# Order of work in a TensorE-bound attention and FFN kernel: weight splits, layer-norm tiles and the tail

**Profile.** The page is one execution under the profiler, slowest core; times in us unless marked ns, Lnnn a source line. Parts: engine busy times, 40 slices in busy tenths (PEclk is TensorE's granted clock), DMA queues, the critical chain, the costliest instruction groups (busy, mean ns, idle before and its releaser), DMA issues.

```text
span 1243.2 us, 20680 instructions
## 1 busy us (share of the span) xinstructions
PE 1226.4 (99%) x5880; PEld 1028.2 (83%) x5880; DVE 711.8 (57%) x1638; ACT 749.9 (60%) x2169; POOL 578.9 (47%) x512
## 2 busy tenths in 40 slices
PE   9999999999999999999999999999999999999998
PEld 7778888888888888888888888888888888888877
DVE  7776554545545545555555555555545455567677
ACT  5776556666655565666556656655566666556543
POOL 4532646336452656326453556336463364334223
PEclk9999999999999999999999999999999999999999
DMA  6553545445444445444443454435454454523203
GB/s 203 176 164 111 170 138 165 144 136 176 148 156 135 148 147 172 148 135 152 153 162 116 163 166 152 158 120 169 137 166 143 135 177 142 187 85 116 81 26 136
DMA packets 209563, 180.72 MB, mean 145 GB/s; under 512 B 12096, under 2 KB 162368, under 8 KB 209536
## 3 DMA queue, kind: packets, MB, share of 16 engines
q1 hardware_dynamic: 205504, 167.55, 41.1%
q0 software_dynamic: 4032, 12.85, 3.4%
HBM read 101.45 MB, written 78.91 MB: 145 GB/s over the span
## 4 chain that ended last, share of the span: by engine, by line
PE 83%; issue 6%; POOL 6%; DVE 2%; ACT 2%; DMA 1%; POOLq 0%; SPq 0%; DVEq 0%
PE ps L1535 81%; POOL wo_lo L593 1%; POOL ring L634 1%; POOL vT L642 1%; PE ps L1560 1%; POOL wo_hi L591 1%; PE ps L1664 0%; PE ps L1570 0%; DMA prob<-turned_s 0%; POOL raw L602 0%; DMA turned_s<-prob 0%; POOL selected L759 0%; DMA acc<-in_L_attn_hidden_states 0%; ACT vT L833 0%; ACT dist L863 0%
## 5 line engine op out<-in xcount | busy, mean ns | idle before, releaser
L1535 PE MATMUL ps<-xnT,wqkv_hi 128*128 (+2 forms) x1560 | 479.8, 389 | 0.0
L634 POOL TENSOR_TENSOR ring<-ring_whole,pT_hi 128x512 fp32r<-128x512 f32 x189 | 244.3, 1295 | 392.7 <-ACT pT_hi L824 391.4
L1535 PEld LDWEIGHTS ps<-xnT,wqkv_hi 128*128 128x128 f32 x1560 | 290.0, 188 | 58.2
L1535 PE MATMUL ps<-xnT,wqkv_lo 128*128 (+1 forms) x780 | 302.7, 388 | 0.0
L833 ACT ACTIVATE prob<-prob,negmax 128x256 f32<-128x256 f32 (+1 forms) x384 | 176.7, 462 | 151.0 <-DVE negmax L1188 120.0
L1535 PE MATMUL ps<-wo_hi,oT_hi 128*128 128x512 f32 x512 | 200.1, 391 | 0.8 <-DVE oT_lo L1159 0.8
L1535 PE MATMUL ps<-wo_lo,oT_hi 128*128 128x512 f32 x512 | 199.6, 390 | 0.0
L1535 PE MATMUL ps<-wo_hi,oT_lo 128*128 128x512 f32 x512 | 199.2, 389 | 0.0
L824 ACT ACTIVATE pT_hi<-ring_whole 128x512 fp32r<-128x512 f32 x189 | 117.9, 624 | 119.6 <-DMA ring_whole<-turned 65.0
L1165 DVE TENSOR_TENSOR acc<-ps,acc 128x512 f32 (+1 forms) x128 | 88.4, 690 | 154.5 <-PE ps L1535 154.5
L846 ACT ACTIVATE prob<-prob,rinv 128x256 f32<-128x256 f32 (+1 forms) x384 | 150.1, 463 | 37.7 <-DVE rinv L1194 37.7
(11 more groups left out here) (159 smaller groups left out, 1739.6 us busy)
## 6 DMA issues: line engine op xcount, KB each, us to landing
turned<-ring_whole SPq DMA_DIRECT2D x189, 256.0 KB, 2.1
ring_whole<-turned SPq DMA_DIRECT2D x189, 256.0 KB, 2.9
turned_v<-vT SPq DMA_DIRECT2D x32, 256.0 KB, 2.0
turned_s<-prob SPq DMA_DIRECT2D x32, 256.0 KB, 2.1
prob<-turned_s SPq DMA_DIRECT2D x32, 256.0 KB, 2.8
turned_s<-vT SPq DMA_DIRECT2D x32, 256.0 KB, 2.0
vT<-turned_s SPq DMA_DIRECT2D x32, 256.0 KB, 3.8
vT<-turned_v SPq DMA_DIRECT2D x31, 256.0 KB, 2.7
```

The costliest lines, as they stand in the source:

```text
L634: pool.tensor_tensor(ring_slot(c), whole_slot(c), pT_hi[:, c % 2, :].bitcast(F32), ALU.subtract).then_inc(pT_lo_done, 1)
L1535: ins = pe.matmul(dst, l, r, start=start and m == 0, stop=stop and m == n - 1)
```

**Timings so far.**

| | before |
|---|---|
| median of 3 runs | 1247.01 us (1245.76 to 1247.64) |
| profiled execution: its own time | 1244.83 us |
| its span | 1243.2 us |
| TensorE matmul busy | 1226.4 us (99%) |
| VectorE / ScalarE / GpSimd busy | 711.8 / 749.9 / 578.9 us |
| granted TensorE clock | 1.00 |
| TensorE not busy, 0 to 120 us | 5.6 us |
| 1140 to 1180 / 1180 to 1200 us | 1.3 / 1.3 us |
| 1200 to 1230 / 1230 to 1243.2 us | 0.9 / 4.0 us |

**Task.**

```python
def block(x):                       # x: 8 x 256 x 512, fp32; 32 heads, 8 key/value heads, D = 128
    h = layernorm(x)
    qkv = h @ w_qkv
    scores = q @ k.T * D ** -0.5    # per head, four query heads share one k and v
    bias = -slope[head] * sqrt(max(i - j, 0)), -inf where j > i
    x = x + (softmax(scores + bias) @ v) @ w_o
    y = layernorm(x)
    hits = softmax(y @ centroids.T / 0.1) > 0.01          # 64 clusters
    dense = y @ weight.T + ffn_bias
    return x + where(any(hits, clusters) and any(hits, rows)[assignments], dense, 0)
```

**Patch.** GpSimd's first unit of a group: low part 0 comes behind the first output-weight split as before, then the sum of the scores and low part 1 ahead of the second split, and parts 2 and 3 ahead of splits 2 and 3. Layer norms in units 2, 30 and 31 treat tile 0 at step 4, tiles 1 and 2 at step 5, and tile 3 after the first tile of the output projection, where before it was two at step 4 and two at step 5. In unit 31 VectorE adds the bias to scores 0 and 1 ahead of `cluster_hits`. In the tail, `dense(1, 3)` is cut in two around `apply_v(u, 1)`, GpSimd takes low parts 0 and 1 ahead of the scores' sum, and part 2 after `with_bias(1, 2)`; the last unit's transfers are issued in another order.

```diff
--- before.py
+++ after.py
@@ -307,6 +307,12 @@
         def is_second(u):
             return isinstance(u, int) and u == 1
 
+        def ln_tiles_at(u, i):
+
+            if u < 2:
+                return {4: (0, 1), 5: (2, 3)}.get(i, ())
+            return {4: (0,), 5: (1, 2), PROJ_OUTS: (3,)}.get(i, ())
+
         def score_bank(u, i):
 
             return FIRST_SC[i] if is_first(u) else SC[i % 2]
@@ -554,8 +560,18 @@
             turn_rest(UNITS - 3)
             turn_second(UNITS - 3)
             unit(UNITS - 2)
-            turn_v(UNITS - 1)
-            turn_first(UNITS - 1)
+            last = UNITS - 1
+            turn_v(last)
+            scores_out(last, 0)
+            scores_in(last, 0)
+            scores_out(last, 1)
+            turn_out(last, 0)
+            turn_out(last, 1)
+            turn_in(last, 0)
+            turn_in(last, 1)
+            turn_out(last, 2)
+            scores_in(last, 1)
+            turn_in(last, 2)
             for t, n in STORES:
                 sp.wait_ge(final, t + n)
                 sp.dma_start(out[t * P:(t + n) * P, :].rearrange("(t p) d -> p t d", p=P),
@@ -678,13 +694,15 @@
                 sum_scores(u, 0)
 
                 pool.wait_ge(wo_mm, g * (4 * QUADS) + 4)
-                for h in range(HPG):
+                split_o(g, 0)
+                load_after(g, NC)
+                pT_lo_part(u + 1, 0)
+                sum_scores(u, 1)
+                for h in range(1, HPG):
+                    pT_lo_part(u + 1, h)
                     split_o(g, h)
-                    if h < 2:
-                        load_after(g, NC + h)
-                    pT_lo_part(u + 1, h)
-                    if h == 0:
-                        sum_scores(u, 1)
+                    if h == 1:
+                        load_after(g, NC + 1)
                 pool.wait_ge(raw_split, g * (2 * NC) + 2 * NC)
                 pool.sem_inc(wo_ready, 1)
                 pT_lo_part(u + 1, 4)
@@ -762,14 +780,14 @@
             for j in range(TPQ):
                 with_bias(0, j)
             plain_body(UNITS - 1)
-            for j in range(TPQ):
-                if j == TPQ - 1:
-                    pT_lo_part(UNITS, 2)
-                with_bias(1, j)
-                if 0 < j < TPQ - 1:
-                    pT_lo_part(UNITS, j - 1)
-                if j == 1:
-                    sum_scores(UNITS - 1, 1)
+            with_bias(1, 0)
+            with_bias(1, 1)
+            pT_lo_part(UNITS, 0)
+            pT_lo_part(UNITS, 1)
+            sum_scores(UNITS - 1, 1)
+            with_bias(1, 2)
+            pT_lo_part(UNITS, 2)
+            with_bias(1, 3)
             for p in range(2, QUADS):
                 for j in range(TPQ):
                     with_bias(p, j)
@@ -913,9 +931,11 @@
                     if L is not None and i < PROJ_OUTS:
                         if i == 2:
                             ln_root(L)
-                        if i >= 4:
-                            ln_hi(L, 2 * i - 8, quad)
-                            ln_hi(L, 2 * i - 7, quad)
+                        for j in ln_tiles_at(u, i):
+                            ln_hi(L, j, quad)
+                if L is not None:
+                    for j in ln_tiles_at(u, PROJ_OUTS):
+                        ln_hi(L, j, quad)
                 if attn:
                     oT_hi_part(u, 2)
                     oT_hi_part(u, 3)
@@ -1297,8 +1317,8 @@
                         else:
                             if i == 4:
                                 ln_apply(L, 3, source, t_u)
-                            ln_lo(L, 2 * i - 8, quad)
-                            ln_lo(L, 2 * i - 7, quad)
+                            for j in ln_tiles_at(u, i):
+                                ln_lo(L, j, quad)
                 if is_first(u):
                     turn_scores(u, 0)
                     add_bias(u, 0)
@@ -1335,10 +1358,12 @@
                 add_out(u, 1)
                 if p is not None:
                     cluster_bias(p)
+                    if p == 1:
+                        add_bias(u, 0)
+                        add_bias(u, 1)
                     cluster_hits(p)
                 if p == 0:
                     dense_part(p, source, 0)
-                if p is not None:
                     add_bias(u, 0)
                     add_bias(u, 1)
                 if p == 0:
@@ -1732,8 +1757,8 @@
                     if L is not None and PROJ_OUTS > i >= 4:
                         if attn and i == 4:
                             pe.wait_ge(scores_biased, u * BIASED - 1)
-                        ln_transpose(L, 2 * i - 8)
-                        ln_transpose(L, 2 * i - 7)
+                        for j in ln_tiles_at(u, i):
+                            ln_transpose(L, j)
                 if attn:
                     if proj:
                         pe.wait_ge(qk_lo_done, u * 5 + 4)
@@ -1864,10 +1892,11 @@
             pe.wait_ge(dense_out, TPQ + FFN_TAIL)
             apply_v(u, 0)
             pe.wait_ge(scores_biased, u * BIASED - 1)
-            dense(1, 3)
+            dense(1, 3, (0, 1))
             pe.wait_ge(cl_exp_done, 3)
             apply_v(u, 1)
             transpose_probs(u, 3)
+            dense(1, 3, (2, 3))
             apply_v(u, 2)
             transpose_probs(u, 4)
             apply_v(u, 3)
```

**Outcome.** The kernel needs nearly the same time, 0.46% less.

| | before | after |
|---|---|---|
| median of 6 runs | 1247.09 us (1245.76 to 1248.95) | 1240.86 us (1240.34 to 1243.55) |
| profiled execution: its own time / span | 1244.83 / 1243.2 us | 1241.91 / 1240.3 us |
| TensorE matmul busy | 1226.4 us | 1225.9 us |
| VectorE / ScalarE / GpSimd busy | 711.8 / 749.9 / 578.9 us | 711.5 / 747.9 / 578.6 us |

The ratio is 0.9954, 95% interval 0.9942 to 0.9967: 6.2 us less by the medians, and 4.1 to 7.2 us by the interval. The work of every engine is what it was.

The account below looks back on a forecast made before the run. TensorE was taken to bound the kernel, so only its idle time could be won. Groups 3.6, layer norm -0.6 and tail 2.7 summed to 5.7 us, so 1241.3 us, between 1238.5 and 1245.

Parts of the forecast that it names:

- TensorE bounds the kernel and only its idle time can be won: Whole kernel: TensorE matmuls busy 1226.4 of 1243.2 us, no matmul taken away; other engines have slack.
- The group waits: Once per group, TensorE's six 0.5 us waits for low part 1 go: 3.0 us plus 0.6 us refill.
- The refill of the pipeline after a stop: TensorE's restart after each stop: 0.6 us added for the six group waits; also counted in the tail's 2.7 us.
- The layer norm: Units 2, 30, 31: old waits of 1.8 us go, new waits of 2.4 us come, so 0.6 us lost.
- tile 3's low part: Scores in units 2, 30 and 31 wait for it: 0.8 us of new wait each, together 2.4 us.
- The tail: Unit 31 and after: 1.3 us bias wait and 0.9 us low part 1 wait go; with refills 2.7 us won.
- The last 4 us stay: End of kernel: the last 4 us after TensorE remain as before.

**Why the prediction was right, and the step that missed.**

The forecast was 1241.3 us (1238.5 to 1245), 5.7 us less than before. The measured median is 1240.86 us against 1247.09, ratio 0.9954 (0.9942 to 0.9967), so 6.2 us less. The main cause of the outcome is the order of GpSimd at the first unit of each group: with low part 1 of the probabilities ahead of the second output-weight split, and nothing else changed, the kernel took 1241.85 us against 1246.69 us (0.9965, interval 0.9951 to 0.9979), and TensorE was busy for all 800 us from 200 to 1000 us.

"By the marks" below means lengths between four starts on TensorE that all traces share: the scores by key in unit 2, the first layer-norm transposes in unit 30, the cluster logits in unit 31, and the last stretch of 54 matmuls.

- **TensorE bounds the kernel and only its idle time can be won.** Right: its busy time moved by 0.5 us (1226.4 to 1225.9) and the other engines' by 2 us or less.
- **The group waits, forecast 3.6 us.** Right, and a little more: six waits of 0.49 to 0.51 us went, and the stretch between units 2 and 30 became 3.96 us shorter in the whole change, 4.11 us alone. The refill of the pipeline after a stop was put at 0.1 us each (and at 0.25 us each in the tail), and that term was too small: a unit with such a wait took 36.35 us from its scores to the next unit's, and one without took 35.56 us, so a recorded wait of 0.5 us cost 0.79 us, and the six cost 4.75 us. The whole change did not win all of that. In the last group TensorE now waits 0.31 us for the output weight, whose splits come later, and that unit took 0.17 us more; the forecast had no such wait. The new layer-norm order took 0.10 us more in unit 3, and four more units were longer by 0.5 us together (0.37 of it in one, where TensorE was idle for 0.07 us), for which no cause is shown.
- **The layer norm, forecast 0.6 us lost.** Tile 0 alone, then two, then one was to remove two waits and to add one ahead of the scores in three units. Right in mechanism and sign. The waits of 1.2 and 0.6 us for a tile not yet applied went; in each of the three units TensorE stood 0.76 us for tile 3's low part, against 0.8 forecast. By the marks: 0.47 us won in unit 2 and 1.28 us lost from unit 30 to unit 31's logits, together 0.81 us lost. The forecast counted no refill here, with three stops in place of two. With the layer-norm order alone the kernel took 1247.82 us (ratio 1.0007, 0.9998 to 1.0016), which time alone does not tell from no change; the waits in the trace do.
- **The tail, forecast 2.7 us.** Unit 31's bias ahead of the cluster hits and the new orders behind it were to take away a wait of 1.3 and one of 0.9 us. Here a step failed. With only the edits of unit 31's bias order and of the tail the gain is 2.2 us (1243.68 us, ratio 0.9981, 0.9972 to 0.9991, and 2.17 us by the marks), and the term was over-sized by 0.5 us. The step that failed is that all the tail's orders together give that gain and leave no wait behind. The bias of unit 31's scores ahead of the cluster hits alone gave 2.93 us by the marks (1243.00 us, which the times do not tell from the 1243.68): it took away the 1.3 us wait, and, as softmax starts earlier (3.4 us in the changed kernel, where some 3 us were forecast), the 0.9 us wait for low part 1 as well. The other tail orders then gave 0.76 us back: with low part 1 ahead of the scores' sum, the sum starts 1.26 us later, the maximum and the exponentials with it, and high part 2 stands behind them on ScalarE, so TensorE waits 0.64 us for low part 2. With only the sum put back ahead of low part 1 in the changed kernel, that wait went, and the kernel took 1239.81 us against 1240.86, with intervals that overlap, and 61.63 us from the logits to the last stretch, where the changed kernel took 63.46, or 62.46 without the lower clock told below. What the new order of transfers and the cut of `dense(1, 3)` give by themselves no run shows.
- **The last 4 us stay.** Right: the last stretch of matmuls starts 2.93 us earlier in the profile, and the span is 2.9 us shorter.

The sum of the marks is 3.96 + 0.47 - 1.28 + 1.25 = 4.40 us, with the tail taken from the changed kernel's own profile. That profile has a piece at a lower granted clock, worth 1.0 us, with which the tail is 2.25 us and the sum 5.4 us, inside the timed 4.1 to 7.2 us. The spans differ by only 2.9 us because the changed kernel's profiled execution also reached the first transposes 1.41 us later (27.87 against 26.46 us), in a part of the program that is the same. How much of the timed difference between 5.4 and 6.2 us is such scatter is not settled.

The cost of a stop can be read in the rows of the kernel before. One of the six waits:

```profile
339.52 0.39 PE L1535 MATMUL ps<-xnT,wqkv_lo 128*128 x1
340.40 0.50 PE L1535 MATMUL ps<-pT_hi,v_hi 128*128 128x512 f32 x1 [0.49 <-POOL ring L634]
340.73 0.39 PE L1535 MATMUL ps<-ring,v_hi 128*128 128x512 f32 x1
```

A matmul of 512 columns is recorded with 0.39 us (the profile models the ends of matmuls), but those in a row start every 0.23 us. So 0.16 us of each is hidden only as long as the next follows: the one at 340.40 is late by 0.49 + 0.16 = 0.65 us. The next starts 0.33 us behind it in place of 0.23, another 0.10 us, and the last 0.04 us of the 0.79 lie behind. The Trainium skill, TensorE: Matmul & The Clock Gate, section "Single matmul latency", puts the part of a bf16 matmul's time that does not depend on its columns at 166 ns at full clock. The operands here are of another type, but the 0.16 us of the trace agrees.

**What to carry to other kernels.**

An order of work that makes one operand earlier makes another later: follow what is displaced to its last reader, also through engines that run their own program in order. Here TensorE was not waiting for the displaced sum itself, yet the sum held the exponentials, which held a high part in the same queue. Where several reorderings are made together in a kernel bound by one engine, compare the starts of marks that all traces share: parts that were not changed repeated within 0.2 us, where 11 runs gave an interval of about 2 us. Changed parts repeated only within 0.6 us, so a difference below that needs its wait shown as well. And count a wait of TensorE with its restart: here a recorded 0.5 us cost 0.79 us.

**What the runs showed of the hardware that was not expected.**

**The start scatters by up to 3.4 us.** TensorE's first layer-norm transposes began at 26.46, 27.87, 26.54, 27.41, 26.57, 29.89, 26.82 and 26.82 us in the eight traces, though that part of the program is the same in all. The latest had a granted clock of 0.96 in the first 40 us, the others 1.00. From there to unit 2 the traces still differ by 0.8 us, though that part of the program is the same too: in two of them a wait for `early_x` was 1.6 us in place of 0.8.

**The granted clock can fall under a busy TensorE.** In the changed kernel's profiled execution (columns as above):

```profile
1210.00:1215.00 5.00, 4.90 (x37) 4.60 (x37) 3.34 (x11) 3.76 (x12) 0.00 (x0) 0.89 0.00 0
1215.00:1220.00 5.00, 5.00 (x23) 3.81 (x21) 2.40 (x7) 3.35 (x12) 1.37 (x2) 0.77 0.00 0
```

A mean of 0.77 lies between the two levels, full speed at 2.4 GHz and half at 1.2 GHz. TensorE had been busy for 4.90 of the 5 us before, as in the kernel before, which kept 1.00 there. From the transposes of the last turned chunk to the last stretch it took 30.32 us, and 29.30 to 29.37 us in the seven other traces, which gives the 1.0 us by which its stretch from the logits to the end is too long. What set it off the runs do not show.
